# A fused attention and expert kernel: when routed rows are sent, and when ternary weights are made

## What was changed

A part's 8 sends run before the low halves of its period, in one run. SyncE loads x ahead of the four weight pieces. Block loads wait for the table and for the sends of 6 of 8 parts; the wait for the rest and for the pads stands ahead of the load of block 16. The pads are written by SyncE in blocks 0 to 3. VectorE waits for the stores of x1 and the low halves ahead of the table. The ternary pieces come one block earlier (sums 0 to 2, means 3, rounding 3 to 5, turning 6), their loads are issued a block ahead, their VectorE work stands behind the block's splits, and its last step goes to ScalarE. Buffers are put in another order in the memory, so that the rows being sent lie under ternary weights.

```diff
-SUMS, MEANS, QUANTS, TURNS = (1, 2, 3), 4, (5, 6, 7), 8
+SUMS, MEANS, QUANTS, TURNS = (0, 1, 2), 3, (3, 4, 5), 6
+PADS, WHOLE = (0, 1, 2, 3), 3 * PARTS // 4
...
@@ SyncE
-                more = part_at(n, "weights")
-                if more is not None:
-                    load_piece(4 * more)
-                    load_piece(4 * more + 1)
                 if n and part_at(n, "load") is not None:
                     load_x(part_at(n, "load"))
-                if more is not None:
-                    load_piece(4 * more + 2)
-                    load_piece(4 * more + 3)
-
-            pads(sp, range(0, E // 2))
+                if part_at(n, "weights") is not None:
+                    for q in range(4):
+                        load_piece(4 * part_at(n, "weights") + q)
+
             sp.wait_ge(b2_saved, 32)
             for s in range(2):
-                sp.wait_ge(rows_sent[s], SENT)
-            for n in range(STAGES):
-                sp.wait_ge(low_done[n], PIECES // STAGES)
-            sp.wait_ge(pads_sent, 16 * E + 16)
+                sp.wait_ge(rows_sent[s], SENT // PARTS * WHOLE)
             sp.wait_ge(tables, 1)
...
+            tern_in_piece(0)
+            tern_in_piece(1)
             for n in range(2, 4):
                 sp.wait_ge(hid_mm, PAIRS * (n - 1))
                 load_block(n)
...
+                if n + 1 in SUMS:
+                    tern_in_piece(2 * SUMS.index(n + 1))
+                    tern_in_piece(2 * SUMS.index(n + 1) + 1)
+                if n + 1 in QUANTS:
+                    tern_in_piece(6 + 2 * QUANTS.index(n + 1))
+                    tern_in_piece(6 + 2 * QUANTS.index(n + 1) + 1)
+                if n in QUANTS:
+                    tern_out_piece(2 * QUANTS.index(n))
+                    tern_out_piece(2 * QUANTS.index(n) + 1)
+                if n + 4 == 4 * WHOLE - 8:
+                    for s in range(2):
+                        sp.wait_ge(rows_sent[s], SENT)
+                    sp.wait_ge(pads_sent, 16 * E + 16)
                 if n + 4 < NBLK:
                     sp.wait_ge(hid_mm, PAIRS * (n + 3))
                     load_block(n + 4)
...
-                if n + 1 in SUMS:
-                    tern_in_piece(2 * SUMS.index(n + 1))
-                    tern_in_piece(2 * SUMS.index(n + 1) + 1)
-                if n in QUANTS:
-                    tern_out_piece(2 * QUANTS.index(n))
-                    tern_out_piece(2 * QUANTS.index(n) + 1)
-                if n + 1 in QUANTS:
-                    tern_in_piece(6 + 2 * QUANTS.index(n + 1))
-                    tern_in_piece(6 + 2 * QUANTS.index(n + 1) + 1)
+                if n in PADS:
+                    pads(sp, range(2 * PADS.index(n), 2 * PADS.index(n) + 2))
                 if n == TURNS:
                     for s in range(2):
                         sp.wait_ge(tern_saved[s], 16 * 3)
+                        sp.wait_ge(rows_sent[s], SENT)
+                    sp.wait_ge(pads_sent, 16 * E + 16)
@@ GpSimd
                 if u is not None:
                     numbered(u)
+                    send(u)
                 if more is not None:
-                    low_half(4 * more + 1)
-                if u is not None:
-                    send(u, range(0, TJ * TOP // 2))
-                if more is not None:
-                    low_half(4 * more + 2)
-                    low_half(4 * more + 3)
-                if u is not None:
-                    send(u, range(TJ * TOP // 2, TJ * TOP))
+                    for q in range(1, 4):
+                        low_half(4 * more + q)
...
-            for s in range(2):
-                pool.wait_ge(rows_sent[s], SENT)
+            pool.wait_ge(tables, 1)
@@ ScalarE
-            pads(act, range(E // 2, E))
...
-            for s in range(2):
-                act.wait_ge(rows_sent[s], SENT)
...
+            def tern_values(n):
+
+                act.wait_ge(tern_clip, n + 1)
+                if n >= 2:
+                    act.wait_ge(tern_saved[n % 2], 16 * (n // 2))
+                a.activation(ternq[n % 2], tern[n % 2], ACT.Identity, bias=unmagic[:, 0:1]).then_inc(tern_quant, 1)
...
                 if t is not None:
                     rounded(t)
+                if n in QUANTS:
+                    tern_values(2 * QUANTS.index(n))
+                    tern_values(2 * QUANTS.index(n) + 1)
@@ VectorE
+            for n in range(XA):
+                dve.wait_ge(x1_out[n], 16 * len(range(n, PARTS, XA)))
+            for n in range(STAGES):
+                dve.wait_ge(low_done[n], PIECES // STAGES)
             v.tensor_scalar(block_row[:], at, float(VOID // BLK), float(BLK), ALU.min, ALU.mult).then_inc(tables, 1)
...
-            def tern_values(n):
+            def tern_clipped(n):
...
                 step(v.tensor_scalar(w, w, tscale[:, n // 2:n // 2 + 1], MAGIC, ALU.mult, ALU.add))
-                step(v.tensor_scalar(w, w, MAGIC - 1.0, MAGIC + 1.0, ALU.max, ALU.min))
-                if n >= 2:
-                    dve.wait_ge(tern_saved[n % 2], 16 * (n // 2))
-                v.tensor_scalar(ternq[n % 2], w, MAGIC, None, ALU.subtract).then_inc(tern_quant, 1)
+                v.tensor_scalar(w, w, MAGIC - 1.0, MAGIC + 1.0, ALU.max, ALU.min).then_inc(tern_clip, 1)
...
-                if n in SUMS:
-                    tern_sums(2 * SUMS.index(n))
-                    tern_sums(2 * SUMS.index(n) + 1)
-                if n == MEANS:
-                    tern_means()
-                if n in QUANTS:
-                    tern_values(2 * QUANTS.index(n))
-                    tern_values(2 * QUANTS.index(n) + 1)
...
                 if more:
                     split(n + 1, 2)
                     split(n + 1, 3)
+                if n in SUMS:
+                    tern_sums(2 * SUMS.index(n))
+                    tern_sums(2 * SUMS.index(n) + 1)
+                if n == MEANS:
+                    tern_means()
+                if n in QUANTS:
+                    tern_clipped(2 * QUANTS.index(n))
+                    tern_clipped(2 * QUANTS.index(n) + 1)
@@ TensorE
-            for n in range(STAGES):
-                pe.wait_ge(low_done[n], PIECES // STAGES)
...
+                if n == MEANS:
+                    pe.wait_ge(tern_sum, 6)
+                    mm(ps[:, 7, 0:6], ones[:], tsum[:], True, True).then_inc(tern_total, 1)
                 if unit_at(n, "turn3") is not None:
                     turn3(unit_at(n, "turn3"))
...
                 narrow_block(n, e_done)
-                if n == MEANS - 1:
-                    pe.wait_ge(tern_sum, 6)
-                    mm(ps[:, 7, 0:6], ones[:], tsum[:], True, True).then_inc(tern_total, 1)
```

More of the change, by code:

```diff
@@ L168, in build @@
         s1 = ExitStack()
+        rows = pair_sb("rows", [P, TJ, ROW], U16, s1)
+        x_slot = pair_sb("x_slot", [P, TJ * TOP], U32, s1)
+        zrow = sb("zrow", [P, 2, ROW], U16, s1)
         xa = [sb(f"xa{n}", [P, TJ, D], F32, s1) for n in range(XA)]
@@ L175, in build @@
         prT = sb("prT", [M, TJ * P], F32, s1)
-        rows = pair_sb("rows", [P, TJ, ROW], U16, s1)
         stage = [sb(f"stage{n}", [P, 1024], F32, s1) for n in range(STAGES)]
@@ L199, in build @@
         rk2 = sb("rk2", [P, TJ * TOP], F32, s1)
-        x_slot = pair_sb("x_slot", [P, TJ * TOP], U32, s1)
-        zrow = sb("zrow", [P, 2, ROW], U16, s1)
         counts = sb("counts", [P, 2], F32, s1)
@@ L215, in build @@
         meta = pair_sb("meta", [P, 2, ROW - 2 * D], U16, s2)
-        hid = pair_sb("hid", [P, 2, BLK], F32, s2)
-        hidh = sb("hidh", [P, 2 * RING, BLK], F16, s2)
-        hidl = sb("hidl", [P, 2 * RING, BLK], F16, s2)
         by = sb("by", [P, 2, D], F32, s2)
@@ L222, in build @@
         wdT = sb("wdT", [P, KH, D], BF16, s2)
+        hid = pair_sb("hid", [P, 2, BLK], F32, s2)
+        hidh = sb("hidh", [P, 2 * RING, BLK], F16, s2)
+        hidl = sb("hidl", [P, 2 * RING, BLK], F16, s2)
         xe_all = sb("xe_all", [P, XBUFS, TPU, D], F32, s2)
@@ L277, in build @@
         pads_placed = sem("pads_placed")
-        tern_sum, tern_total, tern_mean, tern_quant = (
-            sem(n) for n in ("tern_sum", "tern_total", "tern_mean", "tern_quant"))
+        tern_sum, tern_total, tern_mean, tern_clip, tern_quant = (
+            sem(n) for n in ("tern_sum", "tern_total", "tern_mean", "tern_clip", "tern_quant"))
         tern_saved, tern_back = pair("tern_saved"), sem("tern_back")
@@ L534, in _ @@
                         sp.wait_ge(tern_saved[s], 16 * 3)
-                    for n, turned in enumerate((wgT, wuT, wdT)):
-                        sp.dma_start_transpose(out=turned[:], in_=tern_rows[n]).then_inc(tern_back, 16)
+                        sp.wait_ge(rows_sent[s], SENT)
+                    sp.wait_ge(pads_sent, 16 * E + 16)
+                    for w, turned in enumerate((wgT, wuT, wdT)):
+                        sp.dma_start_transpose(out=turned[:], in_=tern_rows[w]).then_inc(tern_back, 16)
             for s in range(2):
@@ L585, in numbered, with send @@
                 o.clear()
```

(20 more changed lines are left out.)

## The computation

```python
x = x + softmax((ln(x) @ W.T + b) @ (ctx @ W.T + b).T) @ ctx           # layer 0, attention
w = top-2 of softmax(ln(x) @ w_router)                                  # of 8 experts
x = x + sum_i w_i * (gelu(ln(x) @ w1[i] + b1[i]) @ w2[i] + b2[i])       # layer 0, experts
q = ln(x) @ Wq.T + bq; k = ctx @ Wk.T; v = ctx @ Wv.T + bv
x = x + softmax(q @ k.T / 16) @ v @ Wo.T + bo                           # layer 1, attention
# layer 1, feed-forward: weights rounded to -1, 0, 1 times their mean magnitude ("ternary"),
# activations rounded to 8 bits by row
g, u = act_quant(ln(x)) @ tern(w_gate).T, act_quant(ln(x)) @ tern(w_up).T
x = x + act_quant(relu(g)**2 * u) @ tern(w_down).T
```

## Baseline

| | us |
|---|---|
| median of 3 runs | 896.29 |
| lowest, highest | 896.2, 896.79 |
| the profiled execution's own time | 895.89 |
| its span | 894.0 |
| TensorE busy in the span | 714.3 (80%) |
| VectorE, ScalarE, GpSimd busy | 561.4, 505.4, 361.4 |

### One profiled run, no edit

One profiled execution on the slowest core, in us unless ns is written; L12 is line 12 of the kernel. 1 busy time (PEld: TensorE's weight loads), 2 busy tenths in 40 slices (PEclk: granted clock), 3 DMA queues, 4 the chain that ended last, 5 costly groups with the idle time before them and its releaser, 6 DMA issues.

```text
span 894.0 us, 18246 instructions
## 1 busy us (share of the span) xinstructions
PE 714.3 (80%) x5240; PEld 564.5 (63%) x5240; DVE 561.4 (63%) x1669; ACT 505.4 (57%) x986; POOL 361.4 (40%) x644
## 2 busy tenths in 40 slices
PE   5667655640987876698999999999999999996664
PEld 4546644530766754586887888788878887874311
DVE  4769866651323433533578777877787778776863
ACT  5667655420421311234567877787778777875763
POOL 2524666755021211133563535453535353534210
PEclk9785555655889997898999999999999999999865
DMA  7555664226144243372334435354535354434321
GB/s 236 183 186 168 220 190 146 102 100 186 38 83 125 41 107 93 100 132 37 61 60 63 85 75 80 67 84 67 89 69 85 61 89 74 73 52 68 71 53 47
DMA packets 154572, 88.28 MB, mean 99 GB/s; under 512 B 104924, under 2 KB 149615, under 8 KB 154481
## 3 DMA queue, kind: packets, MB, share of 16 engines
q1 hardware_dynamic: 138801, 66.86, 30.7%
q0 software_dynamic: 14304, 18.92, 12.7%
q10 hardware_dynamic: 1376, 1.36, 0.6%
HBM read 33.50 MB, written 31.32 MB: 73 GB/s over the span
## 4 chain that ended last, share of the span: by engine, by line
PE 54%; POOL 13%; issue 9%; DVE 8%; DMA 7%; ACT 5%; SPq 3%; ACTq 0%; POOLq 0%; DVEq 0%
PE ps L1352 52%; POOL sent L593 7%; PE ps L1355 2%; POOL w2l L576 2%; DMA xe_all<-in_L_ffn_w_up 1%; SPq L449 1%; POOL w1l L576 1%; DMA xe_all<-in_L_ffn_w_gate 1%; POOL x_rows L630 1%; DMA xe_all<-in_L_ffn_w_down 1%; ACT hh L886 1%; DVE stat L964 1%; ACT hq L891 1%; SPq L536 1%; DVE hh L1234 1%
## 5 line engine op out<-in xcount | busy, mean ns | idle before, releaser
L1352 PE MATMUL ps<-bxT,w1h 128*128 128x256 f16 x1248 | 220.9, 284 | 53.5 <-ACT hid L817 33.6
L630 POOL DMA_INDIRECT x_rows<-by,meta x78 | 125.4, 1608 | 336.4 <-ACT by L828 310.6
L817 ACT ACTIVATE hid<-ps,bcols 128x256 f32<-128x256 f32 x312 | 127.1, 469 | 134.2 <-DVE hidl L1158 96.7
L1352 PE MATMUL ps<-bxT,w1l 128*128 128x256 f16 x624 | 176.6, 283 | 0.0
L1352 PEld LDWEIGHTS ps<-bxT,w1h 128*128 x1248 | 124.6, 102 | 80.6 <-issue 55.6
L1352 PE MATMUL ps<-w2h,hidh 128*128 x624 | 171.0, 274 | 0.0
L1352 PE MATMUL ps<-w2l,hidh 128*128 x624 | 170.5, 273 | 0.0
L1352 PE MATMUL ps<-w2h,hidl 128*128 x624 | 170.5, 273 | 0.0
L1156 DVE CAST hidh<-hid 128x512 f16<-128x512 f32 x156 | 67.1, 430 | 89.7 <-ACT hid L817 50.6
L1158 DVE TENSOR_TENSOR hidl<-hid,hidh 128x512 f16<-128x512 f32 x156 | 108.0, 692 | 5.4
L593 POOL DMA_INDIRECT sent<-rows,x_slot x64 | 64.1, 1001 | 28.4 <-issue 17.0
(11 more groups left out here) (193 smaller groups left out, 1293.9 us busy)
## 6 DMA issues: line engine op xcount, KB each, us to landing
stage<-in_L_ffn_w SPq DMA_DIRECT2D x32, 512.0 KB, 4.5
xa<-in_x SPq DMA_DIRECT2D x8, 512.0 KB, 4.7
x_rows<-xa SPq DMA_DIRECT2D x8, 512.0 KB, 5.2
xe_all<-x_rows SPq DMA_DIRECT2D x16, 256.0 KB, 2.9
out<-xe_all SPq DMA_DIRECT2D x16, 256.0 KB, 2.4
xe_all<-in_L_ffn_w_gate SPq DMA_DIRECT2D x4, 512.0 KB, 4.9
xe_all<-in_L_ffn_w_up SPq DMA_DIRECT2D x4, 512.0 KB, 5.8
xe_all<-in_L_ffn_w_down SPq DMA_DIRECT2D x4, 512.0 KB, 4.6
```

The source lines that it names most:

```text
L630: g.indirect_dma_start(x1_rows, bass.IndirectOffsetOnAxis(tail_ids(meta[n % 2][:], U32)[:, h, :], 0), by[:, h, :], None, compute_op=ALU.ad ...
L817: last = a.activation(hid[nth % 2][:, c, :], ps[:, nth % 3, c * BLK:(c + 1) * BLK], ACT.Gelu_apprx_tanh, bias=bcols[:, bass.ds(e * KH + (3 ...
L1352: return nc.tensor.matmul(out_, lhsT, rhs, start=first, stop=last)
```

## Forecast, written ahead of the run

Two stretches were taken as bound by something other than TensorE's arithmetic: the late handover from routing to blocks, and VectorE's waits for ternary loads. 896.3 - 13 (handover) - 38 (ternary) = 845 us, range 835 to 862.

## On the chip

The kernel now needs 6.8% less time.

The changed kernel took 833.87 us in the median of 4 runs (832.75 to 834.36), against 896.25 us for the kernel before in 4 runs (890.07 to 896.79): a ratio of 0.9317, with a 95% interval of 0.9275 to 0.9359. The profiled execution took 833.76 us, with a span of 831.9 us. TensorE's busy time hardly moved (714.3 to 708.8 us); what went is its idle time.

The account below looks back on a forecast made before the run.

Parts of the forecast that it names:

- both mechanisms: Late routing handover to the blocks, and VectorE held by ternary loads ahead of block splits; TensorE starves behind both.
- the third move: Ternary stretch: the last rounding step goes to ScalarE, busy 56 of 195 us; part of the 38 us gain.
- 38 us from the ternary blocks: From 225 to 420 us: 48 of 195 us lost by TensorE, of which 38 us are won.
- the reference rate: TensorE's later rate, 334 matmuls in 40 us, by which the ternary stretch's 1230 matmuls need 147 us.
- The 10 us set aside: Ternary loss that stays: 5 us of start-up at a low clock, 5 us around the first unit's load.
- The last step on ScalarE, which has room.: Ternary stretch: the last step moves to ScalarE, busy 56 of these 195 us.
- 13 us at the handover, of which 2 are lost to later weight pieces.: Routing's end: 15 us from block 0 not awaiting the last sends, less 2 for later weight pieces: 13.
- 15 less 2: Handover to the blocks: 15 us gained, 2 us lost to weight pieces that come later.
- the 2 us: Handover: a loss of 2 us because weight pieces come later.
- The way to a slower kernel: Low halves delay staging, 40 us; SyncE holds block loads, half of 38 us returns: 904 us; slower 0.03.

## Looking back

### Why the prediction was right, and where each size fell short

The forecast was 845 us, with 835 to 862 as its range, from 13 us at the handover to the blocks and 38 us in the ternary blocks. The direction and both mechanisms were right. The measured 833.87 us lies 11 us below the forecast and 1 us below the low end, because both terms were too small. It came that near partly by luck: the third move, the last rounding step on ScalarE, cost some 7 us that the forecast did not have, and without it the kernel takes 825.8 us, 19 below the forecast.

**The main cause.** The ternary loads stalled TensorE through a closed chain: SyncE issued them behind a block load that waited for TensorE, VectorE waited for them (9.4 to 12.9 us, six times) ahead of a block's splits into high and low halves, ScalarE's activations waited for the splits, and TensorE for ScalarE, 30.6 us in five waits. The stretch from the first block matmul to the first unit's load took 168.0 us before and 122.5 us after, 45.5 of the 62 us. TensorE's idle time gave 28.0 of them and its busy time 17.5: 56 matmuls fewer fell before the point, and the others ran faster, at a granted clock of 0.97 instead of 0.89. So part of the gain is clock. With the ternary part alone put back the kernel took 880.3 us, and the stretch 169.7 us. Either way of opening the chain is enough for most of it: with the loads early and the work ahead of the splits (all on VectorE) the stretch took 117.3 us; with the loads late and the work behind the splits (its last step on ScalarE) 132.8 us. So the gains of the two aren't to be added. Both kernels also make the ternary pieces one block earlier than the kernel before, and no run shows what that alone is worth.

**The second cause.** The blocks started 17.5 us sooner. With block loads waiting for the rows of all parts again, the kernel took 844.7 us and the first block matmul came 10.7 us later: that much is the relaxed wait. The rest comes from the counts of rows, which the table of blocks needs: they were ready 6.3 us sooner than before.

**"38 us from the ternary blocks."** It was 45.5. The step that failed is the reference rate. The prediction took 334 matmuls in 40 us, which is the rate beside the units of layer 1. Some matmuls of the units take longer: in the trace before, from 420 to 460 us, the float32 ones of 256 columns took 405 ns and those of 512 columns 379 ns, those of the blocks 273 ns. In the ternary stretch only the blocks run, and the trace after shows 357 in 40 us there:

```profile
220.00:240.00 20.00, 20.00 (x178) 16.81 (x177) 11.63 (x17) 6.76 (x16) 4.21 (x3) 1.00 0.61 126
240.00:260.00 20.00, 20.00 (x179) 16.84 (x177) 11.18 (x20) 6.71 (x16) 5.26 (x4) 1.00 0.86 209
```

At that rate the 1230 matmuls from 225 to 420 us need 138 us (1230 x 40 / 357), so 57 us were lost there and not 48. The Trainium skill, "TensorE: Matmul & The Clock Gate", section "Back-to-back issue gap", puts the isolated gap at the columns over 2.4 plus 2.5 ns, as an estimate 109 ns for 256 columns; it says that a stream of weight loads and matmuls can differ from that, and gives none for 256. This stream ran close to it, at 40 us / 357 = 112 ns a matmul. The 10 us set aside came out nearly right, but not for the reasons given. The kernel after started its first 1232 matmuls from 207.9 us on in 149.6 us, some 11 more than at that rate. Of these, 5.6 are TensorE's waits for ScalarE, which the prediction did not have; in the first 12.1 us the granted clock was 0.85. With the last rounding step back on VectorE the whole stretch of 115.5 us had no idle microsecond and a mean granted clock of 0.98.

**"The last step on ScalarE, which has room."** This was wrong. ScalarE was busy for 56 of 195 us, but a share of busy time isn't room in its order. It waited for VectorE's clip (the step before the last one), and the block's next activations stood behind that wait. The trace after shows it at the first pair:

```profile
261.74 1.15 ACT L887 ACTIVATE hq<-xe_all,unmagic 128x1024 bf16<-128x1024 f32 x1 [7.12 <-DVE xe_all L1278]
262.40 0.69 DVE L1278 TENSOR_SCALAR xe_all<-xe_all 128x1024 f32<-128x1024 f32 x1
262.91 1.76 SPq L491 DMA_DIRECT2D xe_all<-in_L_ffn_w_up  x2
263.13 1.15 ACT L887 ACTIVATE hh<-xe_all,unmagic 128x1024 bf16<-128x1024 f32 x1 [0.24 <-DVE xe_all L1278]
264.18 0.82 ACT L817 ACTIVATE by<-ps,meta 128x256 f32<-128x256 f32 x2
264.89 1.56 ACT L806 ACTIVATE hid<-ps,bcols 128x256 f32<-128x256 f32 x4
```

The block's output scaling (L817) and activations (L806) start only at 264.18 and 264.89 us, and TensorE resumes at 265.87, after a wait of 2.28 us for them. There are three such waits, 5.6 us in all, and they are all of TensorE's idle time in the stretch. With the last step alone moved back to VectorE, still behind the splits, the kernel took 825.8 us and the stretch 115.5 us. So this move cost 7.0 us of the stretch, and the change won in spite of it. The Trainium skill, the same page, section "Architectural detail", says that ScalarE and VectorE take their queues strictly in order; the trace agrees, with nothing on ScalarE in the 7.12 us.

**"13 us at the handover, of which 2 are lost to later weight pieces."** The forecast was 15 less 2, and it was 17.5. The table was taken to be there near 206 us against 219.5 for the last landing, which is 13.5 of the 15, so the sooner counts were given some 1.5. That is the term that was too small: they came 6.3 us sooner. A part's buffers of rows are used again two parts later, so the cast into them waits until all 8 sends of the older part have landed. Sends ahead of the low halves free them sooner in each part that shares its period with low halves, and that adds up: the fifth of the eight counts was ready at 149.97 instead of 156.81 us, and the three behind it gained nothing more. The prediction looked only at the last cast, which waited 5.75 us before and still waits 4.49 us after. With the low halves between the sends again, a part took 24 us instead of 20.4 us, three of those casts waited over 9 us instead of some 3.5 us, the first block matmul came 10.2 us later, and the kernel took 846.3 us. For the 2 us no run stands by itself. The kernel with the sends split, which keeps the new order of loads and of buffers, had its last count 3.5 us later than the kernel before, on another chip; so their sign may have been right, with the gain of the sends far larger.

**The way to a slower kernel.** It had the low halves pace the four shared periods and SyncE hold block loads behind waits for ternary sums. Neither happened: the periods became shorter (from 22.6 and 23.0 to 20.3 and 20.4 us between the third, fourth and fifth counts), and TensorE ran without a gap from 220 to 257 us, through the blocks with the sums.

### What to carry to other kernels

Where one engine's program issues a load behind a wait for TensorE, and another engine waits for that load ahead of work that TensorE needs, the three form a loop. Issue the load before that wait and the loop is open; here the order of the rest then cost at most a few microseconds. Before a step is moved to an engine with idle time, look at what stands behind it in that engine's order and when its input is ready: here 2.3 us of work in each of three blocks, on an engine that was busy less than a third of the time, cost 7 us. And take the rate at which a bound engine would run free from a stretch with the same mix of work.

### What was not expected

The pace of the routing, where weights are split beside it, hung on when the last of 8 sends of a part left, at 1.27 us each: the same instructions in another order on GpSimd changed a part's time from 24 to 20.4 us. And a wait of 4.5 us ahead of a block's splits on VectorE did not show on TensorE at all (in the kernel with the loads early and the work ahead of the splits, 827.0 us), while waits of 9.4 to 12.9 us at the same place did. What depth of buffers sets the limit between them was not tried.
